# One state-space and attention layer: the product u times B moved to VectorE, the first batch of the projection ordered ahead of the second, query pads set by GpSimd

### Which function is being tuned?

```python
xn = _layernorm(x)                                   # (4, 1024, 128)
x = x + _attn(xn, ...) + _ffn(xn, ...)

def _attn(x, W_in, conv_w, conv_b, W_x, W_dt, b_dt, A_log, D_param, W_out):
    x_branch, z_branch = split(x @ W_in)             # 256 channels each
    x_conv = silu(causal_conv4(x_branch) + conv_b)
    dt_low, Bm, Cm = split(x_conv @ W_x)             # 64, 16, 16
    dt = max(sigmoid(dt_low @ W_dt + b_dt) * (DT_MAX - DT_MIN) + DT_MIN, 1e-4)
    A = -exp(A_log)                                  # (256, 16)
    # for each token t, channel d and state s:
    h = exp(dt_t * A) * h + (dt_t * x_t) * B_t       # u = dt_t * x_t
    y_t = sum over s of h * C_t
    y = (y + x_conv * D_param) * silu(z_branch)
    return y @ W_out

def _ffn(x, ln1_w, ln1_b, w_qkv, w_proj, ln2_w, ln2_b, gate_w, gate_b, w1, w2):
    x = x + softmax(q k^T / sqrt(8)) v @ w_proj      # q, k, v from layernorm(x) @ w_qkv
    x = x + expert[argmax(layernorm(x) @ gate_w + gate_b)](layernorm(x))
    return x
```

### What was edited?

In `main_loop` GpSimd keeps only the spreading of V. VectorE computes u times B for tile n+1 right after the scan of tile n and before the product with C of tile n. In `project` the rows of batch 0 are turned and multiplied before those of batch 1 are normalised; ScalarE's square roots for batch 1 and the exponential of the rates come later, and the first half-batch's h is turned between the x and the z products. In `find_shifts` GpSimd sets the pads of the query stacks.

```diff
 # project, tensor
+            def turn_h(b, c):
+                i = b % 2
+                if c == 0:
+                    pe.wait_ge(second_norm.rows_done, (b + 1) * TPB)
+                for t in range(HALF // P):
+                    mm = pe.transpose(th[c][:, t * P:(t + 1) * P], xh[:, i * TPB + c * HALF // P + t, :], ident[:])
+                mm.then_inc(h_turned, 1)
+
             def stage1(b):
                 i = b % 2
-                pe.wait_ge(second_norm.rows_done, (b + 1) * TPB)
+                pe.wait_ge(first_norm.rows_done, (b + 1) * TPB)
                 for c in range(N_HALF):
...
-                    for src, at, dst, turned in ((xn, b * TPB, tx[c], xn_turned), (xh, i * TPB, th[c], h_turned)):
-                        for t in range(HALF // P):
-                            mm = pe.transpose(dst[:, t * P:(t + 1) * P], src[:, at + c * HALF // P + t, :], ident[:])
-                        mm.then_inc(turned, 1)
+                    for t in range(HALF // P):
+                        mm = pe.transpose(tx[c][:, t * P:(t + 1) * P], xn[:, b * TPB + c * HALF // P + t, :], ident[:])
+                    mm.then_inc(xn_turned, 1)
+                    if not first:
+                        turn_h(b, c)
                     pe.wait_ge(xnT_ready, use + 1)
                     for n in range(2 * HALVES):
                         key = (b, c, "xz"[n // 2] + str(n % 2))
+                        if first and n == HALVES:
+                            turn_h(b, c)
                         fill(key, [(bank(key)[:], w_in[:, n * P:(n + 1) * P], xnT[i][:, cols], True, True)])
 # project, scalar: scale_h is the hT activation, moved
-                    act.wait_ge(h_turned, use + 1)
-                    act.activation(hT[i][:, cols], th[c][:], ACT.Identity, bias=ln_b[:], scale=ln_w[:]).then_inc(hT_ready, 1)
+                    if use:
+                        scale_h(b, c)
                     for h in range(HALVES):
                         at = TAPS - 1 + c * HALF
                         drain((b, c, f"x{h}"), xb[i][:, h, at:at + HALF])
+                    if not use:
+                        scale_h(b, c)
+                    if b == 0 and c == 0:
+                        first_norm.root(act, 1)
...
+                    if b == 0 and c == 0:
+                        second_norm.root(act, 1)
                     key = (b, c, "v")
...
-            for b in range(2):
-                first_norm.root(act, b)
-                second_norm.root(act, b)
+            first_norm.root(act, 0)
+            second_norm.root(act, 0)
             act.wait_ge(weights, 16 * WEIGHT_LOADS)
-            act.wait_ge(a_loaded, 16 * STATE)
-            act.activation(a_rates[:], a_rates[:], ACT.Exp).then_inc(a_exp, 1)
...
+                if s == 0:
+                    act.wait_ge(a_loaded, 16 * STATE)
+                    act.activation(a_rates[:], a_rates[:], ACT.Exp).then_inc(a_exp, 1)
 # project, vector: stage1, then the head of the program
+                    if b == 0 and c == 0:
+                        norm_rows(1, 2)
                     if b + 2 < BATCH:
                         norm_rows(b + 2, c)
...
-            for b in range(2):
-                for step in range(3):
-                    norm_rows(b, step)
+            for step in range(3):
+                norm_rows(0, step)
             dve.wait_ge(weights, 16 * WEIGHT_LOADS)
             for n in range(2):
                 dve.tensor_copy(w_qk[:, n], w_qkv[:, n * P:(n + 1) * P].rearrange("p (g h d) -> p g d h", h=GROUP, d=DK)).then_inc(w_qk_ready, 1)
-            dve.wait_ge(a_exp, 1)
-            dve.tensor_scalar(a_rates[:], a_rates[:], -1.0, None, ALU.mult)
+            for step in range(2):
+                norm_rows(1, step)
...
+                if s == 0:
+                    dve.wait_ge(a_exp, 1)
+                    dve.tensor_scalar(a_rates[:], a_rates[:], -1.0, None, ALU.mult)
 # find_shifts, gpsimd and vector
                 pool.memset(k_stack[g][64:KROWS], 1.0).then_inc(pads_set[g], 1)
+                pool.memset(q_stack[g][64:KROWS], 0.0).then_inc(pads_set[g], 1)
...
-            for g in range(SLOTS):
-                dve.memset(q_stack[g][64:KROWS], 0.0).then_inc(pads_set[g], 1)
 # main_loop, gpsimd
-            for n in range(ALL_TILES):
...
-                pool.tensor_tensor(state[n % RING][:], u[m % SPREAD][:], b_rows[i // HALVES % 2][:, h, :], ALU.mult).then_inc(ub_done, 1)
...
+            for i in range(ITERS):
+                for g in range(SLOTS):
+                    spread_v(i, g)
 # main_loop, vector
+            def times_b(n):
+                i, m, half = n // TILES_I, load_of(n), n // 2 % SPLIT
+                dve.wait_ge(u_loaded[m % SPREAD], 16 * (m // SPREAD + 1))
+                if n % (HALVES * TILES_I) in range(0, 2 * SPLIT, 2):
+                    dve.wait_ge(bc_loaded[half], 32 * (i // HALVES + 1))
+                if n >= RING:
+                    dve.wait_ge(pair_summed, (n - RING) // 2 + 1)
+                dve.tensor_tensor(state[n % RING][:], u[m % SPREAD][:], b_rows[i // HALVES % 2][:, half, :], ALU.mult).then_inc(ub_done, 1)
+
...
+            times_b(0)
             for n in range(ALL_TILES):
                 scan(n)
+                if n + 1 < ALL_TILES:
+                    times_b(n + 1)
                 if n % (TILES_I // PASSES) == 0 and n:
                     copy_sums(n // (TILES_I // PASSES) - 1)
                 times_c(n)
```

More of the change, by code:

```diff
@@ L406, in fill @@
                 mm.then_inc(filled[n % 4], 1)
+            def turn_h(b, c):
[5 more added lines that the diff above has]
+                mm.then_inc(h_turned, 1)
             def stage1(b):
                 i = b % 2
-                pe.wait_ge(second_norm.rows_done, (b + 1) * TPB)
+                pe.wait_ge(first_norm.rows_done, (b + 1) * TPB)
                 for c in range(N_HALF):
                     use = N_HALF * b + c
+                    first = use == 0
                     cols = slice(c * HALF, (c + 1) * HALF)
@@ L460, in drain, with scale_h @@
                 act.activation(out, bank(key)[0:rows, :], func, **more).then_inc(drained[place[key] % 4], 1)
+            def scale_h(b, c):
+                act.wait_ge(h_turned, N_HALF * b + c + 1)
+                act.activation(hT[b % 2][:, c * HALF:(c + 1) * HALF], th[c][:], ACT.Identity, bias=ln_b[:], scale=ln_w[:]).then_inc(hT_ready, 1)
             def stage1(b):
@@ L1002, in times_c @@
                 half = n // 2 % SPLIT
-                if n % (HALVES * TILES_I) in range(0, 2 * SPLIT, 2):
-                    dve.wait_ge(bc_loaded[half], 32 * (n // (HALVES * TILES_I) + 1))
                 h = state[n % RING]
```

### What did one profiled run look like?

How to read it: one execution, slowest core, us unless ns; L and a number is a source line. 1 busy time by engine, 2 the same in 40 slices (tenths; PEclk the granted TensorE clock), 3 DMA queues, 4 the chain that set the end, 5 groups by cost and what they waited for, 6 DMA issues and landing times. The chain is left out here.

```text
span 1396.5 us, 19814 instructions
## 1 busy us (share of the span) xinstructions
PE 1164.0 (83%) x6200; PEld 381.7 (27%) x6201; DVE 1130.6 (81%) x1993; ACT 1047.4 (75%) x1355; POOL 441.6 (32%) x243
## 2 busy tenths in 40 slices
PE   3678398999999979999999989999999986726991
PEld 1333121222222211111111111111111115626991
DVE  5889598999999978989898988989899874932441
ACT  2667398999999969999999999999999980101230
POOL 0011300000000054655455455545554521126034
PEclk9889655555555569999999999999999998857996
DMA  5388892111111046677867568766656419002223
GB/s 169 121 252 263 296 214 67 39 31 46 46 46 31 16 113 154 168 166 173 206 147 184 119 167 196 172 159 143 177 132 170 111 34 283 27 16 91 71 86 98
DMA packets 91867, 181.60 MB, mean 130 GB/s; under 512 B 17952, under 2 KB 50272, under 8 KB 88416
## 3 DMA queue, kind: packets, MB, share of 16 engines
q1 hardware_dynamic: 85568, 174.17, 48.4%
q0 software_dynamic: 2048, 4.20, 1.0%
q10 hardware_dynamic: 4160, 2.10, 0.6%
HBM read 136.91 MB, written 43.52 MB: 129 GB/s over the span
## 5 line engine op out<-in xcount | busy, mean ns | idle before, releaser
L935 ACT ACTIVATE main_prob<-main_score 128x1024 f32<-128x1024 f32 x512 | 489.6, 1037 | 27.6 <-PE main_score L950 27.5
L912 POOL TENSOR_TENSOR main_state<-scan_u,scan_b_rows 128x1024 f32<-128x1024 f32 x128 | 326.6, 2570 | 283.2 <-DMA scan_u<-u 247.1
L950 PE MATMUL main_score<-q_stack,k_stack 96*128 96x512 bf16 x1024 | 290.3, 386 | 57.1 <-ACT main_prob L935 46.4
L762 ACT ACTIVATE max_over<-max_gap 128x512 f32<-128x512 f32 x512 | 305.0, 597 | 30.1 <-PE max_second L750 23.0
L998 DVE TENSOR_TENSOR_SCAN main_state<-main_decay,main_state 128x1024 f32<-128x1024 f32 x128 | 292.1, 2282 | 33.6 <-ACT main_decay L927 29.3
L770 DVE CUSTOM_DVE_ANT_0 max_over<-max_second,max_over 128x512 f32<-128x512 f32 x512 | 313.1, 688 | 5.8 <-ACT max_over L762 5.8
L749 PE MATMUL max_gap<-k_max,q_max 32*128 32x512 bf16 x512 | 295.9, 580 | 24.6 <-PEq L223 13.7
L750 PE MATMUL max_second<-k_max,q_max 32*128 32x512 bf16 x512 | 307.7, 603 | 0.0
L963 PE MATMUL main_head_out<-main_prob,main_v_cols 128*32 128x512 f32 x2048 | 274.5, 608 | 0.6 <-ACT main_prob L935 0.6
L1006 DVE TENSOR_TENSOR main_state<-main_state,scan_c_rows 128x1024 f32<-128x1024 f32 x128 | 250.0, 1953 | 3.3
L950 PEld LDWEIGHTS main_score<-q_stack,k_stack 96*128 96x128 bf16 x1024 | 68.8, 97 | 397.6 <-ACT main_prob L935 301.5
(11 more groups left out here) (153 smaller groups left out, 950.3 us busy)
## 6 DMA issues: line engine op xcount, KB each, us to landing
scan_dt<-dt SPq DMA_DIRECT2D x64, 512.0 KB, 4.8
scan_u<-u SPq DMA_DIRECT2D x64, 512.0 KB, 6.6
k_stack<-k_parts SPq DMA_DIRECT2D x48, 192.0 KB
q_stack<-q_parts SPq DMA_DIRECT2D x16, 576.0 KB
q_max<-q_parts SPq DMA_DIRECT2D x32, 256.0 KB
zgate<-proj_zg SPq DMA_DIRECT2D x8, 512.0 KB, 4.8
xconv<-proj_xc SPq DMA_DIRECT2D x8, 512.0 KB, 5.2
dt<-proj_dt SPq DMA_DIRECT2D x8, 512.0 KB, 4.5
```

The source lines that it names most:

```text
L762: act.activation(over[n % BUFFERS][:], gap[n % BUFFERS][:], ACT.Relu).then_inc(gap_cut, 1)
L912: pool.tensor_tensor(state[n % RING][:], u[m % SPREAD][:], b_rows[i // HALVES % 2][:, h, :], ALU.mult).then_inc(ub_done, 1)
L935: act.activation(prob[step % PROBS][:, x % 2 * 2:x % 2 * 2 + 2, :], score[x % 2][:], ACT.Exp, scale=SCALE).then_inc(exp_done, 1)
L950: mm = pe.matmul(score[x % 2][:, k, :], k_stack[g][:, h * SEQ + m * P:h * SEQ + (m + 1) * P], q_stack[g][:, h * SEQ + c * HALF:h * SEQ + ( ...
```

### What were the times without the change?

| what | value |
|---|---|
| time of the profiled execution, its span | 1398.43 us, 1396.5 us |
| busy: TensorE, VectorE, ScalarE, GpSimd | 1164.0, 1130.6, 1047.4, 441.6 us |
| 35 to 70 us (`project`): TensorE, VectorE, ScalarE, GpSimd busy | 23.51, 30.01, 22.17, 0.00 us of 35 |
| 245 to 455 us (`find_shifts`): the same | 209.20, 210.00, 205.15, 0.00 us of 210 |
| 700 to 900 us (`main_loop`): the same | 182.96, 178.50, 187.97, 105.44 us of 200 |
| u times B, GpSimd, L912, x128: shortest, median, longest; first and last start | 2336, 2364, 3428 ns; 500.3 and 1128.0 us |
| times C, VectorE, L1006, x128: the same | 1224, 1733, 3435 ns; 505.1 and 1142.6 us |
| copy of the head sums, VectorE, L1012, x32 | 22.1 us busy, 37.2 us idle before, on TensorE |
| the two steps of the gate, VectorE, L1019 and L1021, x12 each in 575 to 1065 us | 8.9 and 8.3 us busy |

### What was expected?

The prediction took ScalarE to set the main loop's pace at 4.95 us a tile, and VectorE to be fullest in project and busy without a gap in find_shifts. -4 - 5 - 3 = -12 us gave 1384 us, range 1375 to 1393.

### What happened to the run time?

Faster: a run takes 1.2% less time than it did.

The changed kernel takes 1379.38 us (median of 4 runs, 1379.09 to 1381.24) where the kernel before takes 1396.69 us in the same comparison: a ratio of 0.9877, 95% interval 0.9862 to 0.9893. The profiled execution took 1379.50 us, its span is 1377.8 us, 18.7 us shorter than before. The mean granted clock is 0.823 in both.

A forecast was written before the change was run, and what follows sets the result against it.

The forecast's parts named there:

- -4 us for the loop: Main loop: half of ScalarE's 10 us of waiting for the scan comes back, -4 us, between -9 and +6.
- -5 for the projection: Project: batch 0 alone starts ScalarE near 14 us and VectorE's split near 26, about -5 us, less for two table loads.
- -3 for the pads: Find_shifts: VectorE's two pad memsets of 1.76 us and the gap between go, maxima start about 3 us sooner, -3 us.
- both products would take 1.23 us: Main loop: with GpSimd gone, times B and times C on VectorE take 1.23 us each; times C had a 1.95 mean.
- the rival, that the products stay at 1.95 us: Main loop: products keep 1.95 us, VectorE needs 6.2 us a tile against 5.0, about 1543 us; slower by over 0.2%: 0.07.
- VectorE would become as full as ScalarE but not fuller: Main loop: VectorE's tile comes to about 4.9 us, beside ScalarE's 4.95 us a tile.
- half of ScalarE's 10 us of waiting for the scan would stay: Main loop: only half comes back, since a tile with a gate runs over a ScalarE tile by about 1.3 us.
- VectorE's wait for the head sums would be filled by the new product: Main loop: VectorE's 37 us of waiting for head sums are filled by the product u times B.
- the claim that VectorE is busy without a gap in this block: Find_shifts: VectorE has no gap, so removing its two memsets was taken to bring -3 us.

### Why was the prediction right, and where its terms were off?

The main cause of the faster kernel is that GpSimd's product u times B no longer stretches VectorE's product with C in the main loop. That product fell from 1.95 to 1.22 us in the mean, the scans stopped being late, and ScalarE, which sets the loop's pace, stopped waiting for them (9.7 us before, 0 after). The number that shows it: with GpSimd's product cut to 32 of 1024 columns and everything else in its old order, the kernel took 1386.45 us against 1397.26, and with the loop change alone 1386.23. The second cause is the earlier start of the projection, 6.6 us by the ratio of the kernel with that part alone (0.9953). The three parts alone multiply to 0.9926 x 0.9953 x 0.9997 = 0.9876; the whole change measured 0.9877. Each ratio is known to 0.001 or 0.002 only, so that they meet so closely is luck.

The forecast was 1384 us, 1375 to 1393, and 1379.38 was measured: the direction and the mechanism were right, but the terms of the sum (-4 us for the loop, -5 for the projection, -3 for the pads) were not: the loop brought 10 to 11 us, outside the -9 to +6 given for it, the projection 6.6, and the pads nothing. That the sum still came within 5 us owes something to luck, as the loop and the pads missed in opposite directions.

- **That both products would take 1.23 us once GpSimd was out of the way** held: 1.20 and 1.22 us, none of the 256 above 1.23. The stretch is seen tile by tile in the timeline of the kernel before:

```profile
1099.22 1.23 DVE L1006 TENSOR_TENSOR main_state<-main_state,scan_c_rows 128x1024 f32<-128x1024 f32 x1
...
1102.78 5.67 POOL L912 TENSOR_TENSOR main_state<-scan_u,scan_b_rows 128x1024 f32<-128x1024 f32 x2 [6.88 <-DMA scan_u<-u]
1103.02 3.21 DVE L1006 TENSOR_TENSOR main_state<-main_state,scan_c_rows 128x1024 f32<-128x1024 f32 x1
```

  With GpSimd idle the product took 1.23 us. Begun 0.24 us after a GpSimd product, which takes 2.36 us where nothing delays it, it took 3.21: it ended 1.1 us after that product would, so it seems to have stood nearly still until then. The scan, which reads one input from PSUM, took 2.27 to 2.29 us at any time, beside GpSimd or not. The Trainium skill ("SBUF — State Buffer", "Who interferes with whom") says that a VectorE instruction with two SBUF inputs contends with a GpSimd instruction that reads SBUF, and it calls their shared ports an exclusive lock; the trace agrees, 3.21 us beside 1.23. So the rival, that the products stay at 1.95 us and the kernel ends near 1543 us, did not come.
- **That VectorE would become as full as ScalarE but not fuller** held. From 700 to 900 us VectorE was busy 194.59 us of 200 (178.50 before), ScalarE 191.94 (187.97 before). The sums count overlaps of neighbours, so these two do not say which is ahead; the waits do: ScalarE no longer waited for a scan, and VectorE waited 13.4 us for decays.
- **That half of ScalarE's 10 us of waiting for the scan would stay** was wrong. The reason given was that a tile with a gate (two more VectorE steps, which add D times x and multiply by the gate) runs over a ScalarE tile by about 1.3 us. It does start the next scan late, but in the changed kernel that scan ends before ScalarE has done the four exponentials ahead of the next decay, here by 0.6 us:

```profile
1102.90 0.69 DVE L1041 TENSOR_TENSOR y_gated<-main_with_d,main_zg 128x512 f32<-128x512 f32 x1
1103.51 2.28 DVE L1011 TENSOR_TENSOR_SCAN main_state<-main_decay,main_state 128x1024 f32<-128x1024 f32 x1
...
1106.42 1.11 ACT L940 ACTIVATE main_decay<-scan_dt,a_rates 128x1024 f32<-128x1024 f32 x1
```

  So ScalarE's wait for scans was 0. The loop's term was -4 us and measured 10 to 11. A part that the sum left out is the loop's head: before, GpSimd set the pads of the value columns first, and VectorE waited 3.9 us for the first product; now the first scan starts 2.45 us after the block's first instruction, where it was 4.28.
- **That VectorE's wait for the head sums would be filled by the new product** held (37.2 us before, 4.2 after, that being the wait at the very end), but it is not what made the kernel faster. The wait was 43.2 us in the kernel with GpSimd's product cut, which was as fast as with the loop change.
- **That the projection's start was worth 5 us** was right in kind and a little small: 6.6 us for that part alone (interval 4 to 9), and in the trace the last store comes 6.7 us sooner. VectorE's first split (cutting queries and keys into bf16 parts) starts at 24.54 us (26 was forecast; 33.43 before), and 2.3 us of row work moved behind it.
- **That two memsets of 1.76 us taken from VectorE bring 3 us** was wrong; the pads alone measured 0.9997 (0.9986 to 1.0007). VectorE does start its maxima 3.1 us sooner after the block starts. The step that failed is the claim that VectorE is busy without a gap in this block. That was read from 245 to 455 us; earlier in the same trace VectorE waits 5.8 us for the next keys, at 212.7 to 218.5 us, and with GpSimd's pads it waits 9.4 us there. Counted from the block's first instruction the keys are there after 49.9 us, where it was 49.4, so what the maxima gained ahead of this wait is lost in it. The pads have a part in that: GpSimd needs 3.5 us for each of the four and sets them one after the other, SyncE's queue stands behind them with the load of the query stack, and the loads of the next keys, behind that load, are issued 2.0 us later after the block's start. Whether the keys could have come sooner with early pads no run shows. The changed kernel with the query pads given back to VectorE took 1378.62 us, no slower than 1379.38.

### What carries over to other kernels?

Read the mean of an instruction beside its shortest and longest: a product that takes 1.22 us at best and 1.95 in the mean is waiting inside itself, and moving its neighbour's work onto the same engine can be nearly free (153 us of new products for 35 us more busy time here). Before taking a small thing off a full engine, look through its whole block for a wait: 3.1 us won ahead of VectorE's one wait for keys were gone behind it. Follow the semaphore of the moved work too: the queue of loads waited for GpSimd's pads. The place of a copy that frees a single PSUM bank is worth more than its 0.69 us: behind a product of up to 3.4 us, 32 such copies cost 37 us.

### What did the runs show that was not expected?

- Moving the copy of the head sums behind times C, to fill VectorE's 37 us of waiting, made the kernel 37.5 us slower (1434.78 against 1397.26). ScalarE's wait for scores rose from 27.5 to 66.3 us, since TensorE could not start the next sums. After one such stall of 2.27 us TensorE's granted clock stood at 0.50 (1.2 GHz), and eight products took 1.93 us in place of 1.06. In the changed kernel the same copy stands behind a product of 1.20 us that nothing stretches, and ScalarE's wait for scores is 27.2 us.
- In `project`, the floor of dt on VectorE (128x1024 f32, one SBUF input) takes 0.69 us alone and 2.71 where it starts 0.50 us after GpSimd's product of u (137.63 and 137.13 us in the changed kernel). The Trainium skill ("SBUF — State Buffer", "Who interferes with whom") names `tensor_scalar` among the instructions that can enter a two-port mode, in which they too wait for GpSimd; the trace agrees. On the other side, the maxima (one input in PSUM, one in SBUF) kept their 0.69 us beside GpSimd's memsets.
